# Twelve of 416 chunks of each plain edge pass fetched row by row from SyncE's and ScalarE's queues

**Profile.** The page is one execution under the profiler, slowest core; times in us unless marked ns, Lnnn a source line. Parts: engine busy times, 40 slices in busy tenths (PEclk is TensorE's granted clock), DMA queues, the critical chain, the costliest instruction groups (busy, mean ns, idle before and its releaser), DMA issues. The chain is left out here.

```text
span 5482.3 us, 79183 instructions
## 1 busy us (share of the span) xinstructions
PE 4373.6 (80%) x22415; PEld 3142.3 (57%) x22415; DVE 3266.0 (60%) x11020; ACT 1954.4 (36%) x7058; POOL 2970.4 (54%) x3107
## 2 busy tenths in 40 slices
PE   4968887888679898777698688868858896689859
PEld 2645665666468344444365477647847775577736
DVE  8877776766655323655645566662156665566663
ACT  4941111000223111000111366652336666466643
POOL 4777774777534002777421477713447773777620
PEclk8989998999889999887799677778967777677779
DMA  1024443444455333333323344424634442444410
GB/s 45 17 65 119 118 118 104 118 119 118 131 163 187 148 152 149 105 105 105 116 85 99 110 134 133 133 90 160 197 118 134 133 130 84 134 129 133 118 36 24
DMA packets 289186, 632.58 MB, mean 115 GB/s; under 512 B 61822, under 2 KB 154892, under 8 KB 285452
## 3 DMA queue, kind: packets, MB, share of 16 engines
q0 software_dynamic: 140000, 368.06, 24.0%
q1 hardware_dynamic: 144188, 255.04, 13.7%
q10 hardware_dynamic: 4592, 4.59, 0.3%
HBM read 508.27 MB, written 119.19 MB: 114 GB/s over the span
## 5 line engine op out<-in xcount | busy, mean ns | idle before, releaser
L2285 POOL DMA_INDIRECT gat_edges_got<-wide_table,gat_edges_index x1248 | 1197.8, 960 | 536.5 <-issue 509.7
L2510 ACT ACTIVATE gat_edges_got<-gat_edges_got 128x64 f32<-128x64 f32 x4056 | 976.6, 334 | 0.1
L985 POOL DMA_INDIRECT sage_edges_got<-rows_table,sage_edges_index x832 | 795.5, 956 | 313.2 <-issue 250.9
L2556 PE MATMUL gat_edges_agg<-gat_edges_got,XN 128*128 128x260 f32 x2496 | 927.2, 521 | 12.8 <-ACT gat_edges_got L2510 10.0
L2418 DVE TENSOR_TENSOR AGG<-AGG,gat_edges_agg 128x260 f32 x1248 | 521.8, 418 | 416.6 <-PE gat_edges_agg L2556 405.4
L2556 PEld LDWEIGHTS gat_edges_agg<-gat_edges_got,XN 128*128 128x128 f32 x2496 | 601.9, 261 | 140.4 <-ACT gat_edges_got L2510 24.6
L985 POOL DMA_INDIRECT rel_edges_got<-related_table,rel_edges_index x416 | 395.5, 951 | 509.2 <-SPq L82 382.8
L1047 PE MATMUL sage_edges_agg<-sage_edges_got,sage_edges_hot 128*128 128x260 f32 x1664 | 525.4, 425 | 178.3 <-DVE sage_edges_hot L1001 109.1
L2534 PEld LDWEIGHTS gat_edges_maxima<-gat_edges_tops,XN 128*128 128x128 f32 x2496 | 449.0, 265 | 98.2 <-DVE gat_edges_tops L2316 77.3
L2534 PE MATMUL gat_edges_maxima<-gat_edges_tops,XN 128*128 128x4 f32 x2496 | 427.8, 299 | 41.6 <-DVE gat_edges_tops L2316 41.4
L1047 PEld LDWEIGHTS sage_edges_agg<-sage_edges_got,sage_edges_hot 128*128 128x128 f32 x1664 | 282.0, 200 | 305.4 <-DVE sage_edges_hot L1001 204.0
(11 more groups left out here) (490 smaller groups left out, 7285.3 us busy)
## 6 DMA issues: line engine op xcount, KB each, us to landing
ffn_experts_w1s<-in_L_ffn_W_dram SPq DMA_DIRECT2D x112, 512.0 KB, 3.8
related_table<-rel_outs SPq DMA_DIRECT2D x24, 2048.0 KB, 6.3
gat_edges_cold<-cold_hot SPq DMA_DIRECT2D x78, 512.0 KB, 3.8
gat_edges_got<-wide_table,gat_edges_index POOLq DMA_INDIRECT x1248
ffn_weights_w<-in_L_ffn_w_dram SPq DMA_DIRECT2D x16, 1024.0 KB, 7.9
sage_edges_got<-rows_table,sage_edges_index POOLq DMA_INDIRECT x832, 2.8
cold_hot<-sage_edges_sort_flat SPq DMA_DIRECT2D x104, 128.0 KB, 1.9
rows_table<-XN SPq DMA_DIRECT2D x15, 640.0 KB
```

Of the source, the lines that this page charges most:

```text
L985: gp.indirect_dma_start(out=got[:, r, 0:D], out_offset=None, in_=table, in_offset=bass.IndirectOffsetOnAxis(ap=index[:, r:r + 1], axis=0)) ...
L2285: gp.indirect_dma_start(out=got[:, k, :], out_offset=None, in_=table, in_offset=bass.IndirectOffsetOnAxis(ap=index[:, k:k + 1], axis=0)).t ...
L2510: ins = nc.scalar.activation(features, features, ACT.Copy, scale=rows_of(b, k)[:, h * HW + HC:(h + 1) * HW])
L2556: nc.tensor.matmul(agg[:, c % BANKS, 0:TW], hot[:, c % RING, :], rows_of(b, k), start=True, stop=True).then_inc(summed, 1)
```

**Starting point.**

| what | value |
|---|---|
| time, median of 3 runs | 5490.9 us (5483.23 to 5491.45) |
| profiled execution's own time | 5484.0 us |
| its span | 5482.3 us |
| mean granted TensorE clock | 0.838 |
| PE busy | 4373.6 us (80%) |
| DVE busy | 3266.0 us (60%) |
| POOL busy | 2970.4 us (54%) |
| ACT busy | 1954.4 us (36%) |
| gathers of the two `sage_edges` passes (832) | 795.5 us busy |
| gathers of the `rel_edges` pass (416) | 395.5 us busy |
| mean DMA rate | 115 GB/s |

**Task.**

```python
def _sage_conv(x, src, dst, W_l, b_l, W_r):
    gathered = jnp.take(x, src, axis=0)
    summed = jax.ops.segment_sum(gathered, dst, num_segments=N_NODES)
    deg = jax.ops.segment_sum(jnp.ones_like(dst, dtype=x.dtype), dst, num_segments=N_NODES)
    mean_nb = summed / jnp.maximum(deg, 1.0)[:, None]
    return mean_nb @ W_l + b_l + x @ W_r
...
h = jax.nn.relu(_sage_conv(x, src, dst, W1_l, b1, W1_r))
h = _sage_conv(h, src, dst, W2_l, b2, W2_r)
...
x = x + _L1_gnn_ref(_layernorm(x, axis=-1), edge_weight1, L1_gnn_weight, L1_gnn_w_comp, L1_gnn_h_bias, L1_gnn_loop_weight, src, dst, edge_type_16)
```

**Patch.** In each plain edge pass 12 of the 416 chunks are no longer gathered by GpSimd. SyncE fetches chunks 70, 126, ... 406 (seven, every 56th) and ScalarE chunks 84, 164, ... 404 (five, every 80th): VectorE picks the indices of these chunks, SyncE writes them to DRAM and reads them back into one partition, and then each engine loads 16 of them at a time into registers and issues one transfer of 1 KB for each row, 128 for a chunk, into two buffers of its own. SyncE issues its rows in one run and waits only for a free buffer; ScalarE issues one or two rows behind its other work of each chunk. GpSimd gathers the other 404 chunks: twelve turns of 32, then batches of 16 and 4. A fetched chunk has no column of ones in its buffer, so where the pass counts edges, TensorE makes a second product with four columns. The stores of the sort go from SyncE's queue to ScalarE's.

```diff
+class FetchedRows:
+    PLACES = {"sync": range(70, NC, 56), "scalar": range(84, NC, 80)}
+    COUNT = sum(len(places) for places in PLACES.values())
+    BATCH = 16
...
+    def list(self, sp):
+        m = self.m
+        sp.wait_ge(self.picked_in, 2)
+        sp.dma_start(m.listed.rearrange("(p w) -> p w", p=P), self.picked[:, :]).then_inc(self.listed, 16)
+        sp.wait_ge(self.listed, 16)
+        sp.dma_start(self.lines[:, :], row(m.listed)).then_inc(self.lines_in, 16)
...
+    def fetch(self, eng, who, n, k, summed):
+        registers = self.held[who]
+        if n == 0 and k == 0:
+            eng.wait_ge(self.lines_in, 16)
+        if n >= 2 and k == 0:
+            eng.wait_ge(summed, self.PLACES[who][n - 2] + 1)
+        if k % self.BATCH == 0:
+            first = k * self.COUNT + self.first[who] + n
+            eng.load(registers, self.lines[0:1, first:first + (self.BATCH - 1) * self.COUNT + 1:self.COUNT])
+        source = eng.snap(registers[k % self.BATCH], min_val=0, max_val=self.table.shape[0] - 1)
+        eng.dma_start(self.rows[who][k:k + 1, n % 2, :], self.table[bass.ds(source, 1), :]).then_inc(self.rows_in[who][n % 2], 16)
+
+    def during(self, a, c, summed):
+
+        places = self.PLACES["scalar"]
+        n, step = c // places.step, c % places.step
+        if n < len(places):
+            for k in range(P):
+                if k * places.step // P == step:
+                    self.fetch(a, "scalar", n, k, summed)
...
 class ChunkSort (the end of scalar, and sync)
-            sp.wait_ge(self.kept, i + 1)
-            sp.dma_start(m.cold[b * P:(b + 1) * P, q * P:(q + QUAD) * P], self.flat[:, i % 2, :]).then_inc(self.stored[i % 2], 16)
+            a.wait_ge(self.kept, i + 1)
+            a.dma_start(m.cold[b * P:(b + 1) * P, q * P:(q + QUAD) * P], self.flat[:, i % 2, :]).then_inc(self.stored[i % 2], 16)
...
 over_edges, TensorE
-                pe.wait_ge(rows_in[c % RING], (c // RING + 1) * 16)
+                if c in fetched.of:
+                    fetched.wait(pe, c)
+                else:
+                    pe.wait_ge(rows_in[place[c] % RING], (place[c] // RING + 1) * 16)
...
+                if c in fetched.of:
+                    ins = nc.tensor.matmul(agg[:, c % BANKS, 0:D], hot[:, c % RING, :], fetched.taken(c), start=True, stop=True)
+                    if width > D:
+                        ins = nc.tensor.matmul(agg[:, c % BANKS, D:width], hot[:, c % RING, :], m.ones[:, 0:width - D], start=True, stop=True)
+                    ins.then_inc(summed, 1)
```

More of the change, by code:

```diff
@@ L699, in scalar, with end @@
             nc.scalar.copy(self.flat[:, i % 2, :], self.colds[:, :, :].rearrange("p j n -> p (j n)")).then_inc(self.kept, 1)
[L701 to L704, removed]
             b, q = at // CB, at % CB
-            sp.wait_ge(self.kept, i + 1)
-            sp.dma_start(m.cold[b * P:(b + 1) * P, q * P:(q + QUAD) * P], self.flat[:, i % 2, :]).then_inc(self.stored[i % 2], 16)
+            a.wait_ge(self.kept, i + 1)
+            a.dma_start(m.cold[b * P:(b + 1) * P, q * P:(q + QUAD) * P], self.flat[:, i % 2, :]).then_inc(self.stored[i % 2], 16)
+    def end(self, a):
         for u in range(2):
-            sp.wait_ge(self.stored[u], self.count // 2 * 16)
+            a.wait_ge(self.stored[u], self.count // 2 * 16)
 class RootProduct:
@@ L937, in vector, with __init__, pick, registers @@
             me.wait()
+class FetchedRows:
+    PLACES = {"sync": range(70, NC, 56), "scalar": range(84, NC, 80)}
+    COUNT = sum(len(places) for places in PLACES.values())
+    BATCH = 16
+    def __init__(self, m, st, table, column):
+        self.m, self.table, self.column = m, table, column
+        self.rows = {who: st.sb(f"fetched_{who}", [P, 2, D]) for who in self.PLACES}
+        self.picked = st.sb("picked", [P, self.COUNT], I32)
+        self.lines = st.sb("lines", [1, P * self.COUNT], I32)
+        self.picked_in, self.listed, self.lines_in = st.sem("picked_in"), st.sem("listed"), st.sem("lines_in")
+        self.rows_in = {who: [st.sem(f"{who}_rows_in{u}") for u in range(2)] for who in self.PLACES}
+        self.of = {c: (who, n) for who, places in self.PLACES.items() for n, c in enumerate(places)}
+        self.first = {"sync": 0, "scalar": len(self.PLACES["sync"])}
+        self.held = {}
+    def pick(self, v):
+        for who, places in self.PLACES.items():
+            v.tensor_copy(self.picked[:, self.first[who]:self.first[who] + len(places)],
+                          self.m.slot[:, places.start::places.step, self.column]).then_inc(self.picked_in, 1)
+    def list(self, sp):
[4 more added lines that the diff above has]
+        sp.dma_start(self.lines[:, :], row(m.listed)).then_inc(self.lines_in, 16)
+    def registers(self, eng, who):
+        self.held[who] = [eng.alloc_register(f"{self.rows[who].name}_row{j}") for j in range(self.BATCH)]
+    def fetch(self, eng, who, n, k, summed):
[16 more added lines that the diff above has]
+                    self.fetch(a, "scalar", n, k, summed)
+    def wait(self, pe, c):
+        who, n = self.of[c]
+        pe.wait_ge(self.rows_in[who][n % 2], (n // 2 + 1) * P * 16)
+    def taken(self, c):
+        who, n = self.of[c]
+        return self.rows[who][:, n % 2, :]
@@ L959, in over_edges @@
         product = RootProduct(nc, m, st, root[0], root[1], into)
+        fetched = FetchedRows(m, st, table, column)
+        gathered = [c for c in range(NC) if c not in fetched.of]
+        batches = [gathered[first:first + HALF] for first in range(0, len(gathered), HALF)]
+        place = {c: g for g, c in enumerate(gathered)}
         block = st.block()
@@ L963, in _ @@
         def _(a):
+            fetched.registers(a, "scalar")
             for c in range(NC):
@@ L969, in _, with gather @@
                     masks.scalar(a, c)
+                fetched.during(a, c, summed)
+            if sort:
+                sort.end(a)
         @block.sync
         def _(sp):
+            fetched.list(sp)
             product.load(sp)
-            if sort:
-                sort.sync(sp)
+            fetched.registers(sp, "sync")
+            for n in range(len(fetched.PLACES["sync"])):
+                for k in range(P):
+                    fetched.fetch(sp, "sync", n, k, summed)
         @block.gpsimd
         def _(gp):
+            def gather(r):
+                gp.indirect_dma_start(out=got[:, r, 0:D], out_offset=None, in_=table,
+                                      in_offset=bass.IndirectOffsetOnAxis(ap=index[:, r:r + 1], axis=0)).then_inc(rows_in[r], 16)
             gp.wait_ge(ones_in, 1)
-            with gp.Fori(0, NC // RING) as i:
+            with gp.Fori(0, len(gathered) // RING) as i:
                 for h in range(2):
@@ L984, in _ @@
                     for r in range(h * HALF, (h + 1) * HALF):
-                        gp.indirect_dma_start(out=got[:, r, 0:D], out_offset=None, in_=table,
-                                              in_offset=bass.IndirectOffsetOnAxis(ap=index[:, r:r + 1], axis=0)
-                                              ).then_inc(rows_in[r], 16)
+                        gather(r)
+            for b in range(len(gathered) // RING * 2, len(batches)):
+                gp.wait_ge(index_in, b + 1)
+                for j in range(len(batches[b])):
+                    gather(b % 2 * HALF + j)
         @block.vector
@@ L1004, in indices @@
             def indices(b):
-                v.tensor_copy(index[:, b % 2 * HALF:(b % 2 + 1) * HALF], m.slot[:, b * HALF:(b + 1) * HALF, column]).then_inc(index_in, 1)
+                start = batches[b][0]
+                for c in batches[b]:
+                    if c + 1 not in batches[b]:
+                        at = b % 2 * HALF + place[start] - b * HALF
+                        ins = v.tensor_copy(index[:, at:at + c + 1 - start], m.slot[:, start:c + 1, column])
+                        start = c + 1
+                        while start in fetched.of:
+                            start += 1
+                ins.then_inc(index_in, 1)
             v.memset(got[:, :, D:TW], 1.0).then_inc(ones_in, 1)
             indices(0)
+            fetched.pick(v)
             indices(1)
@@ L1032, in _ @@
                 product.vector(v, c, added)
-                if c % HALF == HALF - 1 and c + HALF + 1 < NC:
-                    indices(c // HALF + 2)
+                if c in place and place[c] % HALF == HALF - 1 and place[c] // HALF + 2 < len(batches):
+                    indices(place[c] // HALF + 2)
                 if sort:
@@ L1043, in _ @@
                 pe.wait_ge(hot_in, c + 1)
-                pe.wait_ge(rows_in[c % RING], (c // RING + 1) * 16)
+                if c in fetched.of:
+                    fetched.wait(pe, c)
+                else:
+                    pe.wait_ge(rows_in[place[c] % RING], (place[c] // RING + 1) * 16)
                 if c >= BANKS:
                     pe.wait_ge(added, c - BANKS + 1)
```

(6 more changed lines are left out.)

**Effect.** New time over old: 1.0388, so slower.

| | before | after |
|---|---|---|
| time, median | 5491.03 us (4 runs) | 5699.73 us (5695.22 to 5709.93, 4 runs) |
| ratio | | 1.0388, 95% interval 1.0375 to 1.0400 |
| span of the profiled execution | 5482.3 us | 5700.7 us |

The account below looks back on a forecast made before the run. The prediction took GpSimd's gathers, one every 1.255 us, to bound the three plain edge passes. From 5490.9 us it took 45.2 for 36 fewer gathers and added 4 for lists, products and waits: 5450 us, range 5436 to 5490.

Parts of the forecast that it names:

- What bounds the passes: Plain edge passes: GpSimd sets the pace, one gather every 1.255 us; 12 fewer of 416 in each pass save 45.2 us.
- What SyncE needs for a row: SyncE's one-row transfers: 449 ns plus an estimated 50 ns a row, within 549 ns, so SyncE keeps up, narrowly.
- the 549 ns: SyncE's time for each row: 56 chunks at 1255 ns for 128 rows.
- the 50 ns: SyncE's rows: an estimate for loading registers and gaps, added to 449 ns a row.
- the 499 ns of the prediction: SyncE's cost of a row: 449 ns of issue and register work plus an estimated 50 ns.
- The 449 ns: SyncE's register-addressed transfers of experts' weights, taken as nearest rows: 378 ns of issue, 42 and 29 ns of register work.
- The rival: SyncE's one-row transfers cost 650 ns, over their 549: about 5670 us; slower by over 0.2% had chance 0.19.
- rightly held to keep up: ScalarE's fetched rows: 80 chunks leave 784 ns a row, beside little other work, so it keeps up.
- The 4 us for lists, second products and late rows: Added time: lists at each pass start, second small product of twelve chunks, some waits for late rows; 4 us.

**Why the prediction was wrong.**

**What bounds the passes: right.** The prediction said that GpSimd sets the pace with a gather each 1.255 us and that twelve gathers fewer are worth 3 x 12 x 1.255 = 45.2 us. With the row numbers of each register load put side by side, which shortens SyncE's loads, and every chunk fetched where the change put it, the three passes were 45.3 us shorter and the kernel took 5448.0 us, against the 5450 us forecast. With five chunks a pass fetched by ScalarE alone and none by SyncE it took 5472.2 us, with five by each engine 5457.1; per gather saved that is 1.0 us (15.5/15 and 30.7/30, against the 5487.75 us of before on that chip), a fifth less than 1.255, and what takes the rest was not traced.

**What SyncE needs for a row: wrong, and this is the step that failed.** Ahead of each 16 rows SyncE loads their 16 row numbers into registers. The prediction put a row at 378 + 42 + 29 ns of issue and register work and an estimated 50 ns "for loading registers and gaps", about 500 ns, under the 549 ns that 56 chunks leave for each of 128 rows. It showed nothing of the trace for the 50 ns. The issue was shorter than assumed, 225 ns for a row of 1 KB instead of the 378 ns of a 512 KB transfer, and rows followed each other at 416 ns. But one load of 16 registers took 3.54 us, 221 ns a row. Together that is 637 ns by these terms and 645 ns by the last pass's rows: 82.6 us for a chunk that has 70.3. Each chunk comes 12 us later than the last against the pace of before; SyncE never catches up, and TensorE waits for six of its seven chunks in each pass (14.19 us at chunk 182, 339 us in the three passes). The 549 ns were generous too: they go by the old pace, and at the pace that the prediction itself expects, 404 gathers for 416 chunks, 56 chunks leave 549 x 404/416 = 533 ns.

**The main cause of the outcome** is thus the length of SyncE's register loads, which makes SyncE's seven chunks, 578 us, the length of a pass that took 513 to 515 us before. It is shown by altering the order of the row numbers (loads 3.54 to 1.23 us, kernel 5699.7 to 5448.0 us), by the same order 8 bytes on (loads 3.54 us again, kernel 5746.9 us, one run), by giving SyncE five chunks, 69 apart instead of 56, with the long loads (5457.1 us), and by SyncE's chunks without ScalarE's (5712.2 us, one run).

**Some luck in the repaired kernel.** With the short loads a row costs 416 + 77 = 493 ns, close to the 499 ns of the prediction, but by two errors that cancel: the issue is shorter and the load longer than it said.

**The trace before had the loads.** SyncE's load of one word stands ahead of each of the transfers whose issue was read (line L2996 of the kernel before; ns min/median/max):

```profile
L2996 SPq TENSOR_LOAD <-EXPERT x112: 262/464/567, 1549.3 to 3934.6; - x112
```

The 449 ns were read from the transfer's own line, and the load, three lines above it in the kernel, was left to the guess. One word does not give the price of 16, but the same trace has loads of 14 neighbouring words on VectorE that took 1.34 us and 3.18 us, 95 and 227 ns a word. Added to 449 ns these make 544 and 676 ns a row against the 549 there were: enough to see that the margin was not safe. The Trainium skill states a price in "Runtime: NRT & Kernel Launch", section "Instruction fetch mechanics": about 200 ns a register, "even for bulk". The loads here, which read an on-chip tile, come near it where they start 8 bytes off a multiple of 64 bytes or take words 48 bytes apart (221 ns a register), and differ where neighbouring words start on such a multiple (1234/16 = 77 ns).

**The rival: right in the step and near in size.** The prediction named, as the strongest way to a slower kernel, rows that cost SyncE 650 ns, 582 us for seven chunks and about 5670 us. What came was 645 ns, 578 us and 5699.7 us. But it looked for the cost in the transfer, which was cheaper than assumed; the register loads made it. It had been given too small a chance: a margin of 549 against 499 ns hung on a term that no row of the trace stood behind.

**The other terms.** ScalarE was rightly held to keep up: its five chunks alone make the kernel faster (5472.2 us against 5487.75). The 4 us for lists, second products and late rows fit in the sum, the kernel with short loads being 39.7 us under its own before, but were not measured one by one. Collisions of the one-row transfers with the gathers cost nothing that these runs show.

**What to carry to other kernels.**

Work moved to an idle queue has a price for each item and a deadline for each batch: add up all that the queue does for an item, register loads among it, from rows that show each, and let no guess stand where the margin is a tenth. Put indices that an engine loads into registers side by side, and start each load on an aligned word (multiples of 64 bytes and a start at 112 bytes did here; 56 bytes, and 8 bytes past a multiple of 64, did not). A helper that cannot catch up shows here as an unbroken run of its issues, with TensorE, VectorE and GpSimd all less busy and the former bottleneck waiting for its indices. Part of such waiting can stand under "issue" (246.5 of TensorE's 343.5 us here), so read it by the product that it stands ahead of.

**What the runs showed of the hardware.**

A load of 16 registers took 1.23 us on SyncE where the words are neighbours and start on a multiple of 64 bytes in their tile, and 3.54 us where the neighbours start 8 bytes past one, as long as where the words stand 48 bytes apart. Loads of 14 neighbouring words on VectorE in the kernel before took 1.34 us at the first word of a table, 3.18 us at 56 bytes on and 1.33 us at 112 bytes on. So by these rows a start on a multiple of 16 bytes was enough and one 8 bytes past such a multiple was not; the traces have no other kind of start. ScalarE's loads behave alike (1.30 and 3.68 us).

A transfer of one row of 1 KB, addressed by a register, occupied SyncE for 225 ns and was issued every 416 ns, register loads apart; 1536 of them a pass, from two queues beside the gathers, left the gather's own instruction at 0.95 us. The Trainium skill says in "DMA: Bandwidth & Descriptors", section "Issuing engines are not separate DMA queues", that issuing from several engines saves only the sequencers' time to start the transfers, usually a small part. This kernel is a case where the issuing engine's time is what counts: GpSimd spends 1.255 us on each gather, and with short loads twelve fewer of these a pass won 40 us.
